# Opening and end of the two expert phases: another order of the first tiles' work, two experts' weights loaded by SyncE, a fourth landing group

## The chip, the cores and the metric

The program runs on one core of one Trainium2 chip. The metric is the device time of one execution in microseconds (us), the median of three runs. Five engines work side by side and meet only in semaphores: PE (TensorE, matrix products), DVE (VectorE), ACT (ScalarE), POOL (GpSimd) and SP (SyncE, which here only issues transfers).

## The reference

The input is 2 x 1024 tokens of 512 numbers. Three residual parts follow each other, each behind a layer norm:

```python
x = x + 0.5 * ffn(layernorm(x), ...)      # first expert phase
x = x + mamba2(layernorm(x), ...)         # Mamba2 mixer
x = x + 0.5 * ffn(layernorm(x), ...)      # second expert phase, same weights
```

with the expert part

```python
logits = x @ router_w.T                                   # 8 experts
scores, top_idx = jax.lax.top_k(logits, 2)                # each token takes two
y = einsum('eti,eid->etd', silu(x @ wg) * (x @ wu), wd)   # 512 -> 256 -> 512
out = einsum('etd,te->td', y, comb) + shared_expert(x)    # the shared one has biases
```

Only the two chosen experts of a token are computed in the kernel, and the shared expert for every token.

## The kernel before

The 2048 tokens are 16 tiles of 128 rows, which stay in SBUF as `x`. `macaron_block` calls `ffn_phase` ("ffn1"), `mamba_phase` and `ffn_phase` again ("ffn2"). The order of each engine's work is written out by hand; every wait is a semaphore count. Every matrix product is made of three, on operands that are split in a high and a low part (`in_hi`, `in_lo`, `out_hi`, `out_lo` of the weights).

An expert phase has 55 jobs of 128 rows: 16 tiles for the shared expert and 39 tiles of routed rows. Jobs 0 to 8 are shared (tiles 0 to 8), jobs 9 to 47 are routed, and jobs 48 to 54 are the shared expert's last seven tiles. One pass of the engines' `tick(g)` carries a job: on PE `inner(g)` (L897 to L901, gate and up products), `rows_h(g - 1)` (L909, transpose), `columns(g + 2)` (L869, transpose of a routed tile of `xs`) and `outer(g - 2)` (L934 to L939); on ACT `silu` (L539), `high_h` (L545) and `high_x` (L533); on DVE the product (L654), `low_h` (L658) and, for a shared job, `accumulate` into x (L666).

Ahead of the jobs stands the opening, a loop over the 16 tiles: ACT writes the normalised rows (L494), PE transposes them, ACT and DVE make the high and low part (L516, L623). For each block of four tiles PE makes the router's logits (`score`, L848), ACT copies them (`log_row`, L522), PE turns them (`log_columns`, L855), and ACT takes their low part (`low_logits`, L527). When the logits of half of the tiles are there, DVE picks the first and second expert (`rank_first`, `rank_second`, L694 to L718), PE counts the pairs (`count`, L955, L956), and DVE works out the slot of every row (`places`, the last step is the CAST at L743). That releases POOL's `scatter(half)`: 16 indirect transfers (L407) that write 8 tiles of normalised rows, each to its two slots in the HBM tensor `slots_in`. After the second half DVE's `turns` (L747 to L770) makes the tables of tiles; its first step writes `free_i`, for which SP waits. SP then zeroes the 8 tiles of rows behind the experts' last ones (L339, an address loaded by L338 for each), waits until these and all scatters have landed, and loads routed tiles into `xs` (L314).

The weights of the shared expert (t = 0) and of expert 1 (t = 1) are split by ACT (`round_in`, `round_out`) and DVE (`low_in`, L629, and `low_out`, L635), those of the others by POOL (L381, L383). There is one landing buffer for raw weights, `raw_in` (gate and up) and `raw_out`; POOL loads the next expert's into it (L366, L372, L378) when the low parts of the one before are made. Those loads stand ahead of each scatter on POOL. PE starts job 0 when the low biases are made (`low_biases`, L642), and DVE makes these behind the shared expert's `low_out`.

At the end of a phase each token's two routed results are gathered from the HBM tensor `slots_out` by indirect transfers (L417), four to a group, 32 in all, and DVE adds them to x (`combine`, L678). The first 16 are each token's earlier slot. A group lands in a place of a ring of GROUPS = 3 groups: eight tiles of `xn` and four in `raw_in`. The first three groups are gathered when all of expert 6's tiles are stored (the wait ahead of `ffn_pause`), the fourth when `combine(0)` has freed a place, and the last four when all routed results are stored (`all_stored`, L567, on ACT behind tick 50) and their places are free. DVE makes `combine(0)` and `combine(1)` behind tick 49, and one group behind each later tick.

Of the kernel before, what the change touches and what calls it, by code (L numbers as in the profile page):

```python
# [177 lines left out]
def ffn_phase(nc, phase, x, hidden, w, out, slots_in, slots_out, sem):  # L178
# [16 lines left out]
    XS, YS, GROUP, GROUPS = 3, 2, 4, 3  # L195
    BIG = 3.0e38
    ctx = ExitStack()
    with ctx:
# [58 lines left out]
        s_raw_gate, s_raw_up, s_raw_out = own("raw_gate"), own("raw_up"), own("raw_out")  # L257
        s_in, s_out = sem("in"), sem("out")
# [36 lines left out]
        def landing(n):  # L295

            i = n % (GROUP * GROUPS)
            return xn[:, HALF + i, :] if i < HALF else raw_tiles[:, i - HALF, :]
# [4 lines left out]
        def _(sp):  # L303
# [57 lines left out]
        def _(pool):  # L361
# [23 lines left out]
            def split_in(t):  # L385
                r = t % RIN
                pool.wait_ge(s_raw_gate, 16 * t + 16)
# [3 lines left out]
                pool.wait_ge(s_raw_up, 16 * t + 16)  # L391
                split(in_hi[:, r, :, UP], in_lo[:, r, :, UP], raw_in[:, 1, :, :], s_in, 4 * t + 2)
                if t <= E:
                    load_up(t + 1)

            def split_out(t):
                r = t % ROUT
                pool.wait_ge(s_raw_out, 16 * t + 16)
# [86 lines left out]
        def _(act):  # L485
# [11 lines left out]
            def round_in(t):  # L497
                for raw, cols, loaded in ((0, GATE, s_raw_gate), (1, UP, s_raw_up)):
                    act.wait_ge(loaded, 16 * t + 16)
                    act.activation(in_hi[:, t, :, cols], raw_in[:, raw, :, :], ACT.Copy).then_inc(s_round, 1)  # L500

            def round_out(t):
                act.wait_ge(s_raw_out, 16 * t + 16)
# [68 lines left out]
            for t in range(T):  # L572
# [5 lines left out]
                if t > TPB and t % TPB == 2:  # L578
                    log_row(t // TPB - 1)
                if t == 3:  # L580
# [6 lines left out]
                if t == HALF + 3:  # L587
                    low_logits(0)
# [11 lines left out]
        def _(dve):  # L600
# [24 lines left out]
            def low_in(t):  # L625
                for i, (raw, cols, loaded) in enumerate(((0, GATE, s_raw_gate), (1, UP, s_raw_up))):
                    dve.wait_ge(loaded, 16 * t + 16)
# [4 lines left out]
            def low_out(t):  # L632
                dve.wait_ge(s_raw_out, 16 * t + 16)
# [160 lines left out]
            for t in range(T):  # L794
# [10 lines left out]
                if t == HALF + 3:  # L805
# [27 lines left out]
        def _(pe):  # L833
# [126 lines left out]
            for t in range(T):  # L960
# [3 lines left out]
                if t > TPB and t % TPB == 2:  # L964
                    score(t // TPB - 1)
                if t == HALF + 6:
# [1269 lines left out]
```

## Time and profile before

| What | Value |
|---|---|
| median of the runs | 2556.05 us (2555.48, 2556.05, 2562.78) |
| the profiled execution | 2566.84 us, its span 2565.1 us |
| PE, DVE, ACT, POOL busy | 90%, 67%, 56%, 57% of the span |
| first phase, mixer, second phase | 0 to about 379, to about 2187, to the end |
| granted TensorE clock, mean | 0.955 of full speed |

All times in the rows are microseconds from the span's start, in one profiled execution. A row of a timeline says when an instruction (or a run of equal ones, xN) began, how long it took, its engine, line, operation and operands, and in brackets how long its engine had stood idle before and which engine's result ended that. "remote" in such a bracket is a releaser that no instruction of the profile explains at that moment. A row of a table by windows gives the length of the stretch, the busy time and the number of instructions of PE, PEld (weight loads), DVE, ACT and POOL, the granted clock and the share of the transfer engines. The second expert phase has the same pattern as the first, some 2179 us later.

### The profile page before, as it was taken

To read this page: it belongs to the slowest core of one execution; us is meant where nothing else is said; L and a number is where in the kernel's file an instruction comes from. 1 tells how busy PE (TensorE), PEld (TensorE's weight loads), DVE (VectorE), ACT (ScalarE), POOL (GpSimd) and SP (SyncE) were. 2 spreads that over 40 slices of the span, in tenths; PEclk is the share of its full clock that TensorE was granted. 3 is DMA by queue.
4 is the path that set the end of the run, shared out by engine and by line. 5 is a ranking of instruction groups with operands and counts; after the bars stand their busy time and mean duration, and the time that the engine had idled before them with its cause. 6 is when DMAs were issued, how large, how long until landed. Compare 5 with 4: busy or idle time off the path is not lost. (4 is left out here: it accounts for less than half of the span.)

```text
span 2565.1 us, 44170 instructions
## 1 busy us (share of the span) xinstructions
PE 2307.5 (90%) x11910; PEld 1795.9 (70%) x11910; DVE 1726.1 (67%) x3568; ACT 1431.7 (56%) x2891; POOL 1474.4 (57%) x1306
## 2 busy tenths in 40 slices
PE   5799876899999999999878999999999998579987
PEld 3677664677777777777656777777777776367765
DVE  6422266687878787878867878777888886742225
ACT  5133324667767676767536767677776764513331
POOL 2866331566666666666416666666666664286623
PEclk8899987999999999999889999999999999789998
DMA  8655331343344334433204434343333331266534
GB/s 332 227 175 160 126 105 35 100 103 86 86 96 103 90 86 95 105 88 86 68 12 100 104 89 90 91 106 86 90 106 86 86 94 29 83 226 177 161 120 164
DMA packets 204905, 285.33 MB, mean 111 GB/s; under 512 B 16288, under 2 KB 148458, under 8 KB 204816
## 3 DMA queue, kind: packets, MB, share of 16 engines
q1 hardware_dynamic: 185936, 219.18, 31.3%
q0 software_dynamic: 18880, 65.02, 8.3%
q8 instruction: 48, 0.79, 0.1%
q14 instruction: 41, 0.34, 0.0%
HBM read 225.43 MB, written 58.72 MB: 111 GB/s over the span
## 5 line engine op out<-in xcount | busy, mean ns | idle before, releaser
L1297 POOL TENSOR_TENSOR mamba_mix<-mamba_mix,mamba_scores 128x512 f32<-128x512 f32 x256 | 331.0, 1293 | 278.4 <-ACT mamba_mix L1481 278.4
L1959 PE MATMUL mamba_p_proj<-mamba_xt_lo,mamba_in_hi 128*128 128x512 f32 x1056 | 464.0, 439 | 21.1 <-DVE mamba_bc L1670 13.0
L1960 PE MATMUL mamba_p_proj<-mamba_xt_hi,mamba_in_hi 128*128 128x512 f32 x1056 | 417.3, 395 | 0.0
L1961 PE MATMUL mamba_p_proj<-mamba_xt_hi,mamba_in_lo 128*128 128x512 f32 x1056 | 416.8, 395 | 0.0
L1477 ACT ACTIVATE mamba_mix<-mamba_cum_l,mamba_cum_g 128x128 f32<-128x128 f32 x1024 | 324.6, 390 | 0.0
L1665 DVE SCALAR_TENSOR_TENSOR mamba_xs<-mamba_p_proj,mamba_taps,mamba_xs 128x511 f32<-128x511 f32 (+2 forms) x384 | 285.6, 744 | 38.5 <-ACT mamba_xs L1411 29.4
L1291 POOL TENSOR_TENSOR mamba_xend<-mamba_xdt,mamba_to_end_g 128x512 f32<-128x512 f32 x128 | 160.6, 1255 | 216.7 <-DVE mamba_xdt L1723 216.7
L1696 DVE TENSOR_TENSOR mamba_total<-mamba_p_out,mamba_total 128x512 f32<-128x512 f32 x256 | 177.0, 692 | 149.9 <-PE mamba_p_out L1995 145.4
L654 DVE TENSOR_TENSOR ffn_h<-ffn_p_gu,ffn_sil 128x256 f32<-128x256 f32 x110 | 46.9, 426 | 339.8 <-ACT ffn_sil L539 318.7
L1959 PEld LDWEIGHTS mamba_p_proj<-mamba_xt_lo,mamba_in_hi 128*128 128x128 f32 x1056 | 202.0, 191 | 77.2 <-DVE mamba_bc L1670 13.5
L1961 PEld LDWEIGHTS mamba_p_proj<-mamba_xt_hi,mamba_in_lo 128*128 128x128 f32 x1056 | 200.7, 190 | 45.3
L1960 PEld LDWEIGHTS mamba_p_proj<-mamba_xt_hi,mamba_in_hi 128*128 128x128 f32 x1056 | 201.9, 191 | 40.0
L539 ACT ACTIVATE ffn_sil<-ffn_p_gu 128x256 f32<-128x256 f32 x110 | 42.4, 385 | 332.4 <-PE ffn_p_gu L901 237.6
L2042 PE MATMUL mamba_p_y<-mamba_bc,mamba_state 128*128 128x128 f32 x1024 | 169.8, 289 | 56.9 <-POOL mamba_mix L1297 27.2
L1993 PE MATMUL mamba_p_out<-mamba_out_lo,mamba_g_hi 128*128 128x512 f32 x512 | 210.6, 411 | 9.6 <-issue 6.0
L2042 PEld LDWEIGHTS mamba_p_y<-mamba_bc,mamba_state 128*128 128x128 f32 x1024 | 141.3, 193 | 109.3 <-issue 72.5
L1309 POOL TENSOR_TENSOR mamba_decayed<-mamba_state,mamba_exp_last_g 128x256 f32<-128x256 f32 x256 | 166.7, 651 | 87.6 <-DVE mamba_state L1746 87.6
L1442 ACT ACTIVATE mamba_g_hi<-mamba_zs,mamba_norm_w 128x512 fp32r<-128x512 f32 x128 | 92.3, 724 | 201.3 <-DVE mamba_zs L1684 194.7
L1995 PE MATMUL mamba_p_out<-mamba_out_hi,mamba_g_lo 128*128 128x512 f32 x512 | 204.2, 399 | 0.0
L1994 PE MATMUL mamba_p_out<-mamba_out_hi,mamba_g_hi 128*128 128x512 f32 x512 | 204.2, 399 | 0.0
L1282 POOL TENSOR_TENSOR mamba_square_sum<-mamba_square_sum,mamba_zs 128x512 f32<-128x512 f32 x128 | 170.8, 1334 | 27.5 <-ACT mamba_zs L1465 27.2
L2051 PE MATMUL mamba_p_st<-mamba_xend,mamba_b_rows 128*128 128x256 f32 x512 | 182.2, 438 | 0.0
(335 smaller groups left out, 5493.3 us busy)
## 6 DMA issues: line engine op xcount, KB each, us to landing
mamba_cum_l<-mamba_cum_rows SPq DMA_DIRECT2D x128, 512.0 KB, 6.0
mamba_rise<-mamba_exp_rows SPq DMA_DIRECT2D x256, 128.0 KB, 5.5
ffn_xs<-slots_in SPq DMA_DIRECT2D x78, 256.0 KB, 2.6
slots_out<-ffn_y SPq DMA_DIRECT2D x78, 256.0 KB
mamba_raw_x<-in_t SPq DMA_DIRECT2D x34, 512.0 KB, 7.3
mamba_raw_z<-in_t SPq DMA_DIRECT2D x32, 512.0 KB, 8.0
mamba_raw_out<-out_t SPq DMA_DIRECT2D x32, 512.0 KB, 3.7
slots_out<-ffn_xs SPq DMA_DIRECT2D x1, 9984.0 KB
```

The source lines that it names most:

```text
L1297: pool.tensor_tensor(mix[:, c % 2, :, :], mix[:, c % 2, :, :], scores[:, b * CPB + c, :].unsqueeze(1).broadcast_to([P, GH, P]), ALU.mult). ...
L1477: ins = act.activation(mix[:, c % 2, h, :], cum_l[:, c // 2, h, c % 2 * P:(c % 2 + 1) * P], ACT.Relu, bias=cum_g[:, b * CPB + c, h:h + 1], ...
L1665: dve.scalar_tensor_tensor(dst[:, i:BLK], p_proj[:, ct, 0:BLK - i], tap[:, 0, j:j + 1], dst[:, i:BLK], ALU.mult, ALU.add).then_inc(s_conv, 1)
L1696: dve.tensor_tensor(total[:, tile, :], p_out[:, t % 2, :], total[:, tile, :], ALU.add).then_inc(s_acc, 1)
L1959: pe.matmul(bank, in_hi[:, piece, kk, :], xt_lo[:, kk, c], start=(kk == 0), stop=False)
L1960: pe.matmul(bank, in_hi[:, piece, kk, :], xt_hi[:, kk, c], start=False, stop=False)
L1961: last = pe.matmul(bank, in_lo[:, piece, kk, :], xt_hi[:, kk, c], start=False, stop=(kk == KT - 1))
L1993: pe.matmul(p_out[:, t % 2, :], g_hi[:, ct, c], out_lo[:, ct, :], start=(ct == 0), stop=False)
L1994: pe.matmul(p_out[:, t % 2, :], g_hi[:, ct, c], out_hi[:, ct, :], start=False, stop=False)
L1995: last = pe.matmul(p_out[:, t % 2, :], g_lo[:, ct, c], out_hi[:, ct, :], start=False, stop=(ct == CT - 1))
L2042: pe.matmul(p_y[:, c % 2, 1, ct, :], state[:, 2 * ct:2 * ct + 2, :].rearrange("p h d -> p (h d)"), bc[:, 1, s:s + P], start=True, stop=True)
L2051: pe.matmul(p_st[:, 0:GC], b_rows[:, b * CPB + c, :], xend[:, c, :, :].rearrange("p h d -> p (h d)"), start=True, stop=True).then_inc(s_st, 1)
```

## The change

Four edits, all in `ffn_phase`; the mixer is not touched.

1. The first half is ranked earlier. `score(1)` stands at tile 9 of PE's loop instead of 10, `log_row(1)` at 8 instead of 10, `low_logits(0)` at 9 instead of 11, `rank_first(0)` and `rank_second(0)` at 9 and 10 instead of 11, `places(0)` at 12 instead of 13, `count(0)` at 13 instead of 14. The shared expert's `low_in(0)` moves from tile 7 to tile 13, behind these, and its `low_out(0)` and the low biases from tile 9 to behind the loop.
2. Expert 1's split moves: ACT's `round_in(1)` and `round_out(1)` stand behind ticks 2 and 3 instead of ahead of tick 0; DVE's `low_in(1)` behind `turns`, and `low_out(1)` behind tick 3.
3. The raw weights of experts 1 and 2 are loaded by SP, ahead of its zeroed rows, with semaphores of their own, and POOL's two scatters stand one behind the other.
4. GROUPS is 4. The fourth landing group lies in the buffer of `in_hi` that expert 6 used. 16 gathers stand in the middle of the phase and 16 at its end, `combine(0)` stands behind tick 48, one group behind each later tick, and `all_stored` behind tick 49.

```diff
-    XS, YS, GROUP, GROUPS = 3, 2, 4, 3
+    XS, YS, GROUP, GROUPS = 3, 2, 4, 4
...
+            if i < HALF + GROUP:
+                return raw_tiles[:, i - HALF, :]
+            return in_hi[:, (E - 2) % RIN, i - HALF - GROUP, :].bitcast(F32)
+
+        def landed_gate(t):
+
+            return (s_early_gate, 16 * t) if t in (1, 2) else (s_raw_gate, 16 * max(t - 1, 1))
...
+            for t in (1, 2):
+                for raw, src, gone, n, landed in ((raw_in[:, 0, :, :], w["wg"], s_in, 4 * t - 2, s_early_gate),
+                                                  (raw_in[:, 1, :, :], w["wu"], s_in, 4 * t, s_early_up),
+                                                  (raw_out[:, :, :], w["wd"], s_out, 2 * t, s_early_out)):
+                    sp.wait_ge(gone, n)
+                    sp.dma_start(raw, src[t - 1].rearrange("(k p) i -> p k i", p=P)).then_inc(landed, 16)
             sp.wait_ge(s_zero, 1)
             sp.wait_ge(s_free, 1)
...
-            load_gate(1)
-            load_up(1)
-            load_out(1)
             scatter(0)
-            load_gate(2)
-            load_up(2)
-            load_out(2)
             scatter(1)
...
-            round_in(1)
             log_row(T // TPB - 1)
             low_logits(1)
-            round_out(1)
             for g in range(JOBS):
                 tick(g)
-                if g == LAST + 2:
+                if g == 2:
+                    round_in(1)
+                if g == 3:
+                    round_out(1)
+                if g == LAST + 1:
                     all_stored()
...
-                if t == 7:
+                if t == HALF + 1:
+                    rank_first(0)
+                if t == HALF + 2:
+                    rank_second(0)
+                if t == HALF + 4:
+                    places(0)
+                if t == HALF + 5:
                     low_in(0)
-                if t == HALF + 1:
-                    low_out(0)
-                    low_biases()
-                if t == HALF + 3:
-                    rank_first(0)
-                    rank_second(0)
-                if t == HALF + 5:
-                    places(0)
-            low_in(1)
+            low_out(0)
+            low_biases()
             rank_first(1)
             rank_second(1)
             tick(0)
             places(1)
-            low_out(1)
             tick(1)
             tick(2)
             turns()
+            low_in(1)
             tick(3)
+            low_out(1)
             order_pairs()
...
-                if g == LAST + 1:
-                    combine(0)
-                if g > LAST:
+                if g >= LAST:
                     combine(g - LAST)
...
-                if t > TPB and t % TPB == 2:
+                if t in (TPB + 2, 2 * TPB + 1, 3 * TPB + 2):
                     score(t // TPB - 1)
-                if t == HALF + 6:
+                if t == HALF + 5:
                     pe.wait_ge(s_const, 16)
                     count(0)
```

On POOL, in the opening, before (a row is line, operation, output and inputs, shape, and how many alike):

```order
L447 IOTA ffn_starts 128x8
L366 DMA ffn_raw_in<-wg 128x4x256
L372 DMA ffn_raw_in<-wu 128x4x256
L378 DMA ffn_raw_out<-wd 128x2x512
L407 DMA slots_in<-ffn_xn,ffn_slot 18304x512 x16
L366 DMA ffn_raw_in<-wg 128x4x256
L372 DMA ffn_raw_in<-wu 128x4x256
L378 DMA ffn_raw_out<-wd 128x2x512
L407 DMA slots_in<-ffn_xn,ffn_slot 18304x512 x16
L381 TENSOR_TENSOR ffn_in_hi<-ffn_raw_in,ffn_one 128x4x256
```

And now (L428 is L407, L402 and L404 are L381 and L383):

```order
L468 IOTA ffn_starts 128x8
L428 DMA slots_in<-ffn_xn,ffn_slot 18304x512 x32
L402 TENSOR_TENSOR ffn_in_hi<-ffn_raw_in,ffn_one 128x4x256
L404 TENSOR_TENSOR ffn_in_lo<-ffn_raw_in,ffn_in_hi 128x4x256
L387 DMA ffn_raw_in<-wg 128x4x256
```

The six loads of two experts' weights have left POOL, and its 32 indirect transfers follow each other. On SP, behind the zeroing of the tensors, the queue before:

```order
L331 DMA slots_in<-ffn_xs 128x7x512
L333 DMA slots_out<-ffn_xs 128x39x512
L338 TENSOR_LOAD ffn_free_i
L338 ISA x2
L339 ISA
L339 DMA slots_in<-ffn_xs 128x512
```

And now:

```order
L346 DMA slots_in<-ffn_xs 128x7x512
L348 DMA slots_out<-ffn_xs 128x39x512
L355 DMA ffn_raw_in<-wg 128x4x256
L355 DMA ffn_raw_in<-wu 128x4x256
L355 DMA ffn_raw_out<-wd 128x2x512
L355 DMA ffn_raw_in<-wg 128x4x256
L355 DMA ffn_raw_in<-wu 128x4x256
L355 DMA ffn_raw_out<-wd 128x2x512
L359 TENSOR_LOAD ffn_free_i
L359 ISA x2
L360 ISA
L360 DMA slots_in<-ffn_xs 128x512
```

The six loads stand between the zeroing and the first of the 8 zeroed tiles of rows, in a queue that goes in order; the last three wait for expert 1's low parts. On DVE, around the last step of the first half's slots, before:

```order
L739 TENSOR_REDUCE ffn_slot_f<-ffn_ranking 128x8
L736 TENSOR_TENSOR ffn_ranking<-ffn_pick,ffn_place 128x64
L741 TENSOR_REDUCE ffn_slot_f<-ffn_ranking 128x8
L743 CAST ffn_slot<-ffn_slot_f 128x2x8
L623 TENSOR_TENSOR ffn_in_lo<-ffn_p_dn,ffn_in_hi 128x4x128 x2
L629 TENSOR_TENSOR ffn_in_lo<-ffn_raw_in,ffn_in_hi 128x4x256 x2
L709 TENSOR_TENSOR ffn_ranking<-ffn_p_lg,ffn_ranking 128x64
```

And now:

```order
L760 CAST ffn_slot<-ffn_slot_f 128x2x8
L640 TENSOR_TENSOR ffn_in_lo<-ffn_p_tj,ffn_in_hi 128x4x128
L646 TENSOR_TENSOR ffn_in_lo<-ffn_raw_in,ffn_in_hi 128x4x256 x2
L640 TENSOR_TENSOR ffn_in_lo<-ffn_p_dn,ffn_in_hi 128x4x128 x2
L652 TENSOR_TENSOR ffn_out_lo<-ffn_raw_out,ffn_out_hi 128x1024
L659 TENSOR_TENSOR ffn_bias_in<-ffn_y,ffn_bias_in 1x512
L659 TENSOR_TENSOR ffn_bias_out<-ffn_y,ffn_bias_out 1x512
L726 TENSOR_TENSOR ffn_ranking<-ffn_p_lg,ffn_ranking 128x64
```

The weights' low parts between the two rankings were expert 1's (L629); now they are the shared expert's (L646, L652) with the two biases, and expert 1's stand some 50 instructions further on, behind `turns`.

## Rows read from the trace of the kernel before

**Rows 1.** Table by windows: a stretch of the opening.
```profile
75.00:100.00 25.00, 12.91 (x51) 9.80 (x49) 11.95 (x45) 1.41 (x5) 20.02 (x21) 0.78 0.90 326
```

**Rows 2.** Timeline of POOL in the opening: start, us, engine, line, operation.
```profile
53.23 1.07 POOL L407 DMA_INDIRECT slots_in<-ffn_xn,ffn_slot  x1 [9.07 <-DVE ffn_slot L743]
54.60 1.54 POOL L407 DMA_INDIRECT slots_in<-ffn_xn,ffn_slot  x1 [0.30 <-issue]
...
65.42 1.38 POOL L407 DMA_INDIRECT slots_in<-ffn_xn,ffn_slot  x1 [0.30 <-issue]
...
74.47 0.81 POOL L366 DMA_DIRECT2D ffn_raw_in<-wg  x1
...
77.08 1.03 POOL L407 DMA_INDIRECT slots_in<-ffn_xn,ffn_slot  x1 [0.30 <-issue]
...
96.36 0.97 POOL L407 DMA_INDIRECT slots_in<-ffn_xn,ffn_slot  x1 [0.30 <-issue]
```

**Rows 3.** Waits of ACT, 50 to 125: line, releaser, total us, times, longest.
```profile
ACT ffn_sil L539 <- remote: 29.3, 3, 16.3
```

**Rows 4.** Timeline of ACT, the last wait of the opening.
```profile
99.91 0.38 ACT L539 ACTIVATE ffn_sil<-ffn_p_gu 128x256 f32<-128x256 f32 x1 [16.27 <-remote]
```

**Rows 5.** Timeline of SP's queue in the opening, two windows.
```profile
77.11 7.04 SPq L339 DMA_DIRECT2D slots_in<-ffn_xs  x5
...
83.45 13.53 SPq L339 DMA_DIRECT2D slots_in<-ffn_xs  x4
...
99.97 10.11 SPq L314 DMA_DIRECT2D ffn_xs<-slots_in  x4
```

**Rows 6.** Timeline of PE: job 0, and the first routed tile.
```profile
50.40 0.50 PE L897 MATMUL ffn_p_gu<-ffn_bias_in,ffn_ones 128*128 128x512 f32 x1
...
54.19 0.41 PE L848 MATMUL ffn_p_gu<-ffn_in_lo,ffn_router_hl 128*16 128x512 f32 x1 [0.56 <-DVE ffn_in_lo L623]
...
108.98 0.60 PE L869 MATMUL ffn_p_tj<-ffn_ident,ffn_xs 128*128 128x128 f32 x4
```

**Rows 7.** Timeline of POOL, the gathers.
```profile
297.81 1.05 POOL L417 DMA_INDIRECT ffn_xn<-slots_out,ffn_ordered  x1 [0.16 <-issue]
...
367.08 0.95 POOL L417 DMA_INDIRECT ffn_xn<-slots_out,ffn_ordered  x1 [6.13 <-DVE x L678]
```

**Rows 8.** Timeline of ACT from the first gathers to the end.
```profile
299.74 0.39 ACT L539 ACTIVATE ffn_sil<-ffn_p_gu 128x256 f32<-128x256 f32 x1 [2.36 <-issue]
...
325.65 0.39 ACT L539 ACTIVATE ffn_sil<-ffn_p_gu 128x256 f32<-128x256 f32 x1 [3.74 <-PE ffn_p_gu L901]
...
330.67 0.39 ACT L539 ACTIVATE ffn_sil<-ffn_p_gu 128x256 f32<-128x256 f32 x1 [2.38 <-PE ffn_p_gu L901]
...
355.65 0.39 ACT L539 ACTIVATE ffn_sil<-ffn_p_gu 128x256 f32<-128x256 f32 x1 [8.43 <-remote]
```

**Rows 9.** Timeline of DVE in the opening.
```profile
41.95 1.22 DVE L635 TENSOR_TENSOR ffn_out_lo<-ffn_raw_out,ffn_out_hi 128x1024 fp32r<-128x1024 f32 x1
43.19 0.68 DVE L642 TENSOR_TENSOR ffn_bias_in<-ffn_y,ffn_bias_in 1x512 fp32r<-1x512 f32 x1
...
54.05 2.35 DVE L629 TENSOR_TENSOR ffn_in_lo<-ffn_raw_in,ffn_in_hi 128x1024 fp32r<-128x1024 f32 x2
...
64.73 1.23 DVE L635 TENSOR_TENSOR ffn_out_lo<-ffn_raw_out,ffn_out_hi 128x1024 fp32r<-128x1024 f32 x1
...
75.67 0.39 DVE L747 CAST ffn_free_i<-ffn_starts 1x8 int32<-1x8 f32 x1
...
81.66 0.42 DVE L654 TENSOR_TENSOR ffn_h<-ffn_p_gu,ffn_sil 128x256 f32<-128x256 f32 x1
```

**Rows 10.** The page, transfers: KB each, median us from issue to landing.
```profile
ffn_xs<-slots_in SPq DMA_DIRECT2D x78, 256.0 KB, 2.6
```

**Rows 11.** Timeline of DVE at the end of the phase.
```profile
337.57 5.38 DVE L678 SCALAR_TENSOR_TENSOR x<-ffn_xn,ffn_share,x 128x512 f32<-128x512 f32 x8
342.87 0.42 DVE L654 TENSOR_TENSOR ffn_h<-ffn_p_gu,ffn_sil 128x256 f32<-128x256 f32 x1
```

More of the change, by code:

```diff
@@ L257, in ffn_phase @@
         s_raw_gate, s_raw_up, s_raw_out = own("raw_gate"), own("raw_up"), own("raw_out")
+        s_early_gate, s_early_up, s_early_out = sem("early_gate"), sem("early_up"), sem("early_out")
         s_in, s_out = sem("in"), sem("out")
@@ L297, in landing, with landed_up, landed_out @@
             i = n % (GROUP * GROUPS)
-            return xn[:, HALF + i, :] if i < HALF else raw_tiles[:, i - HALF, :]
+            if i < HALF:
+                return xn[:, HALF + i, :]
+            if i < HALF + GROUP:
[3 more added lines that the diff above has]
+            return (s_early_gate, 16 * t) if t in (1, 2) else (s_raw_gate, 16 * max(t - 1, 1))
+        def landed_up(t):
+            return (s_early_up, 16 * t) if t in (1, 2) else (s_raw_up, 16 * max(t - 1, 1))
+        def landed_out(t):
+            return (s_early_out, 16 * t) if t in (1, 2) else (s_raw_out, 16 * max(t - 1, 1))
         block = ctx.enter_context(nc.Block())
@@ L386, in split_in @@
                 r = t % RIN
-                pool.wait_ge(s_raw_gate, 16 * t + 16)
+                pool.wait_ge(*landed_gate(t))
                 split(in_hi[:, r, :, GATE], in_lo[:, r, :, GATE], raw_in[:, 0, :, :], s_in, 4 * t)
@@ L390, in split_in @@
                     load_gate(t + 1)
-                pool.wait_ge(s_raw_up, 16 * t + 16)
+                pool.wait_ge(*landed_up(t))
                 split(in_hi[:, r, :, UP], in_lo[:, r, :, UP], raw_in[:, 1, :, :], s_in, 4 * t + 2)
@@ L397, in split_out @@
                 r = t % ROUT
-                pool.wait_ge(s_raw_out, 16 * t + 16)
+                pool.wait_ge(*landed_out(t))
                 split(out_hi[:, r, :, :], out_lo[:, r, :, :], raw_out[:, :, :], s_out, 2 * t)
@@ L497, in round_in @@
             def round_in(t):
-                for raw, cols, loaded in ((0, GATE, s_raw_gate), (1, UP, s_raw_up)):
-                    act.wait_ge(loaded, 16 * t + 16)
+                for raw, cols, landed in ((0, GATE, landed_gate), (1, UP, landed_up)):
+                    act.wait_ge(*landed(t))
                     act.activation(in_hi[:, t, :, cols], raw_in[:, raw, :, :], ACT.Copy).then_inc(s_round, 1)
             def round_out(t):
-                act.wait_ge(s_raw_out, 16 * t + 16)
+                act.wait_ge(*landed_out(t))
                 act.activation(out_hi[:, t, :, :], raw_out[:, :, :], ACT.Copy).then_inc(s_round, 1)
@@ L577, in _ @@
                 high_l(t)
-                if t > TPB and t % TPB == 2:
+                if t in (TPB + 2, 2 * TPB, 3 * TPB + 2):
                     log_row(t // TPB - 1)
+                if t == 2 * TPB + 1:
+                    low_logits(0)
                 if t == 3:
@@ L586, in _ @@
                     round_biases()
-                if t == HALF + 3:
-                    low_logits(0)
-            round_in(1)
             log_row(T // TPB - 1)
             low_logits(1)
-            round_out(1)
             for g in range(JOBS):
                 tick(g)
-                if g == LAST + 2:
+                if g == 2:
[3 more added lines that the diff above has]
+                if g == LAST + 1:
                     all_stored()
@@ L625, in low_in @@
             def low_in(t):
-                for i, (raw, cols, loaded) in enumerate(((0, GATE, s_raw_gate), (1, UP, s_raw_up))):
-                    dve.wait_ge(loaded, 16 * t + 16)
+                for i, (raw, cols, landed) in enumerate(((0, GATE, landed_gate), (1, UP, landed_up))):
+                    dve.wait_ge(*landed(t))
                     dve.wait_ge(s_round, 3 * t + i + 1)
@@ L632, in low_out @@
             def low_out(t):
-                dve.wait_ge(s_raw_out, 16 * t + 16)
+                dve.wait_ge(*landed_out(t))
                 dve.wait_ge(s_round, 3 * t + 3)
@@ L963, in _ @@
                     pe.wait_ge(s_const, 8)
-                if t > TPB and t % TPB == 2:
+                if t in (TPB + 2, 2 * TPB + 1, 3 * TPB + 2):
                     score(t // TPB - 1)
-                if t == HALF + 6:
+                if t == HALF + 5:
                     pe.wait_ge(s_const, 16)
```

1 line of the change is left out of this document (removed).

## The prediction

> **What bounds the kernel now.** I read the 40 slices of the page first: the TensorE clock and the busy share fall at the opening, in the middle and at the end of both expert phases, and the mixer between them is untouched by the diff. So the question is what holds PE in those three places. The table by windows of the opening shows how much is there: from 75 to 100 us PE is busy for 12.91 of 25 us at a granted clock of 0.78 [rows 1]. The change can be worth at most a part of such stretches, twice.
>
> The timelines say what PE waits for. POOL issues two runs of 16 indirect transfers, 53.23 to 74.47 and 77.08 to 97.33, with 2.61 us of weight loads between them [rows 2]. While a run lasts, ACT gets PE's results late: three of its silu wait 29.3 us in all for a releaser that the profile cannot name [rows 3], and the longest ends at 99.91, 2.6 us after the last indirect transfer [rows 4]. SP's small instructions are slow in the same stretch: the first five zeroed tiles leave 1.6 us apart, the last three 4.4 us apart [rows 5]. The first routed tile reaches PE at 108.98, 9.07 us after that silu [rows 6]. Its load had been issued at 99.97, so PE's own backlog of shared jobs ended last there, and it was made by the late releases. The same shows in the middle: three ticks take 25.91 us (299.74 to 325.65) where one undisturbed tick takes 5.02, so the 12 gathers that POOL issues from 297.81 on cost 10.85 us [rows 7, 8].
>
> **The opening, part by part.** Ahead of the first half's slots, DVE loses the shared expert's low parts and the biases: 2.35 (the shared expert's twin of the row at 54.05), 1.22 and 2 x 0.68, together 4.9 us [rows 9]. The ranking still waits for logits that PE and ACT now make among earlier tiles, so I take three quarters: scatter(0) starts at about 49.5 instead of 53.23, 3.7 earlier. The bounds are 0 (the logits are last) and 4.9.
>
> The loads between the scatters are gone, 2.6 us, if the second half's slots are there when the first run ends. Against that, two more weight splits run on DVE beside the scatter. Their price is in the rows: the transfer beside DVE's low_in takes 1.54 instead of 0.97, the one beside low_out 1.38 [rows 2, 9], so 0.57 + 0.41 = 1.0 us. The run then ends at 97.33 - 3.7 - 2.6 + 1.0 = 92.0, and by the row of the last silu PE's results are released at 94.6, 5.3 earlier.
>
> The Trainium skill speaks against this edit more strongly: "Advanced Engine Details and Errata", section GPSIMD Details, says that GpSimd and VectorE share an SBUF interface and conflict where a VectorE instruction has two SBUF inputs, as these subtractions have. If GpSimd stood still for all of them, the two new ones would cost 2.35 + 1.22 = 3.6 us instead of 1.0, the opening would lose 2.6 us in each phase, and the sum below would be 2558.8. The trace agrees that there is a conflict but makes it small, 0.57 and 0.41 us, and I stay with the rows.
>
> What is moved is not free. Job 0 of PE waits for the biases' low parts, and these now come behind the slots: 49.5 + 2.35 + 1.22 + 1.36 = 54.4, and three low rows of tiles that the order puts between them, 0.5 each, make it 56. Before, it started at 50.40 [rows 6]. PE has nothing to do in those 5.6 us. That is one tick of 5.02 more to be made good after the release. So I take -5.3 + 5.0 = -0.3 us for the opening by PE's path. Bounds: -5.3, if PE would have stood waiting in the run anyway, and +5.0, if the release does not come earlier.
>
> SP's path must not be later than that. Its first zeroed tile waits for the last weight load, and this for expert 1's low_out behind tick 3. `turns` ends where the product stands now, 81.66 [rows 9]; low_in (2.35), tick 3 and low_out (1.23) make it 86, and the first zeroed tile 87 instead of 77.11. At the slow pace until the run ends (one tile), and six at 1.6, the last one is issued at 101; the routed loads follow some 3 us later, at 104, as they did before (96.98 to 99.97) [rows 5], and the first must land ahead of PE's first routed tile, 94.6 + 9.1 + 5.0 = 108.7. A load lands 2.6 us after its issue [rows 10], so at 106.6: it is hidden, with a cover of 2.1 us. Queued behind it are all routed loads and the stores of results; without that cover each us is paid in full. Behind low_out on DVE waits only `order_pairs`, which the gathers need 200 us later. ACT's rounding of expert 1 behind ticks 2 and 3 lies in idle time, since ACT waits 29.3 us there [rows 3].
>
> **Middle and end.** Four gathers move from the end of the phase to the middle. A gather of the middle cost 10.85 / 12 = 0.9 us, so four more cost 3.6 at that price; at the end, 16 in place of 20 give the same back if they cost the same there. The last four were issued at 367.08 [rows 7], and whether the end waited for them no row decides. I take 0 for the exchange, with 3.6 on both sides as its ends. DVE's two groups at once, 5.38 us, put the product of one tick at 342.87 [rows 11], where the silu of that tick was done at about 341.1 (330.67 + 2 x 5.02 + 0.39) [rows 8]: 1.8 us late. One group a tick earlier removes that. I take half, 0.9, because the silu at 355.65 is held up again by 8.43 us [rows 8], which may hide it. Where the fourth landing group lies, expert 6's weights are used up by then.
>
> **The sum.** Per phase -0.3 + 0 - 0.9 = -1.2 us, twice -2.4. Made against the profiled execution's 2566.84 (span 2565.1 and 1.7 around it) that is 2564.4. The median of the runs shown is 10.8 us lower, so 2553.6. A measurement of this kernel tells 0.3%, or 7.7 us, from no change: 2548.4 to 2563.7 counts as the same.
>
> **Rivals.**
>
> 1. The release is what counts (faster). In the run PE's results come late whatever PE does, so a start 5.6 us later is lost in waiting, and the end of the scatter sets the phase: -5.3 - 0.9 in each, -12.4, 2543.6. For it: 29.3 us of waiting of ACT [rows 3], and PE busy for half of the window [rows 1]. Against it: jobs do get through during the run, three silu in it.
>
> 2. The second half's ranking falls into the first run (slower). PE's logits of the last block stand behind job 0; they began at 54.19, 1 us into the run [rows 6], and would now end at 56 + 3.2 (job 0) + 2, at about 61.3, 12 us into it. Ranking and slots took at most 8.3 us (56.40 to 64.73) [rows 9], so scatter(1) follows without a gap only if the logits are there by 70.8 - 8.3 = 62.5: 1.2 us of cover, against releases that are late by up to 16.27 in a run [rows 4]. If they wait for the run's end, 70.8 + 2.6 = 73.4, scatter(1) runs from about 80.4 to 100.7, 3.4 later than before. With the dearer gathers of the middle not given back at the end, +3.4 + 3.6 - 0.9 = 6.1 per phase, +12.2, 2568.2. It decides as soon as PE's release is late by more than those 1.2 us. Against it: the releases come late one by one, three times in two runs [rows 3], and not all at a run's end.
>
> 3. SP's queue ends last (slower). If the zeroed tiles leave at the slow pace for longer, 4.4 us each from 87, the routed loads begin at about 121 instead of 104, and 15 us of it pass the cover of 2.1 in each phase: 2553.6 + 30 = 2584. In between, 8 us per phase make 2570. Against it: the pace is slow only within POOL's run, which ends at 92.
>
> 4. The change doesn't do what it says: the ranking waits for the logits, scatter(0) starts where it did, and only the 2.6 us of loads stand against a later job 0. Then -2.6 + 1.0 (splits) + 5.0 (tick) - 0.9 = +2.5 per phase, 2561.
>
> **How the numbers follow.** Forecast 0.37 (0.06 faster, 0.28 same, 0.03 slower, by its bounds), its own range 2546 to 2561. Rival 1 0.27, all but 0.01 of it faster. Rival 2 0.22, of which 0.03 within the same. Rival 3 0.06, slower. Rival 4 0.08, 0.06 of it the same. That makes faster 0.32, same 0.38, slower 0.30. The range from 2540 to 2572 leaves out the far side of rival 1 (the bounds of scatter(0) and the gathers at their best) and the far sides of rivals 2 and 3, about 0.2 in all.
>
> **What would show it.** The first indirect transfer at 49 to 50 and 32 of them in a row, the last one over at 92: the ranking and the loads. A gap of several us in the middle of them, filled by a DVE that waits for PE's logits: rival 2. PE's job 0 at 56: the price of the low parts. The first routed tile on PE at 108 to 109 is the forecast, near 104 rival 1, beyond 112 rival 2, or rival 3 if PE waits there for a routed load. In the middle 16 gathers in a row, with three to four ticks that lose 11 to 15 us; at the end, 16 gathers in a row and DVE's groups one by one. I am wrong if the mixer's time changes, or if the opening of the second phase does not repeat the first's.

## The result, and the profile after

| | before | after |
|---|---|---|
| median | 2556.36 us (2555.16 to 2562.78, 8 runs) | 2583.56 us (2580.06 to 2588.30, 7 runs) |
| profiled execution, its span | 2566.84, 2565.1 us | 2579.59, 2577.8 us |
| mean granted TensorE clock | 0.955 | 0.952 |

The change makes the kernel 27.2 us slower: a ratio of 1.0101, 95% interval [1.0089, 1.0113]. The forecast was 2553.6, with a range up to 2572. The time lies beyond it, near the far end of rival 3.

The two profiled spans differ by only 12.7 us, because the profiled execution of before was 10.5 us above its median and that of after 4.0 below. A second profile of the unchanged kernel (before_again, span 2554.7) has the first routed tile on PE at 103.61, not at 108.98 [rows 6]. The comparison below uses it where that matters.

POOL in the opening of after, a timeline (start, us, engine, line, operation, and in brackets the idle time before and its end):

```profile
48.61 1.08 POOL L428 DMA_INDIRECT slots_in<-ffn_xn,ffn_slot  x1 [39.51 <-DVE ffn_slot L760]
49.99 2.07 POOL L428 DMA_INDIRECT slots_in<-ffn_xn,ffn_slot  x1 [0.30 <-issue]
52.37 1.99 POOL L428 DMA_INDIRECT slots_in<-ffn_xn,ffn_slot  x1 [0.30 <-issue]
...
70.04 0.97 POOL L428 DMA_INDIRECT slots_in<-ffn_xn,ffn_slot  x1 [0.30 <-issue]
76.07 0.97 POOL L428 DMA_INDIRECT slots_in<-ffn_xn,ffn_slot  x1 [5.05 <-DVE ffn_slot L760]
...
96.28 0.97 POOL L428 DMA_INDIRECT slots_in<-ffn_xn,ffn_slot  x1 [0.31 <-issue]
```

The first run starts 4.6 us earlier than in [rows 2], and the last transfer ends at 97.25, where it ended before. A gap of 5.05 us between the two runs has taken the gain: DVE's slots of the second half came late. DVE says why:

```profile
63.61 0.23 DVE L726 TENSOR_TENSOR ffn_ranking<-ffn_p_lg,ffn_ranking 128x64 f32<-128x64 f32 x1 [8.78 <-ACT ffn_ranking L542]
...
73.13 0.29 DVE L743 TENSOR_TENSOR_SCAN ffn_upto<-ffn_resets,ffn_p_tl 128x64 f32<-128x64 f32 x1 [5.69 <-remote]
...
80.86 0.15 DVE L764 CAST ffn_free_i<-ffn_starts 1x8 int32<-1x8 f32 x1
...
89.92 1.22 DVE L652 TENSOR_TENSOR ffn_out_lo<-ffn_raw_out,ffn_out_hi 128x1024 fp32r<-128x1024 f32 x1
```

It waits 8.78 us for logits that stand behind PE's job 0, then 5.69 us for PE's counts. PE had these done at 68.00:

```profile
67.81 0.19 PE L971 MATMUL ffn_p_tl<-ffn_both,ffn_ones 128*128 128x64 bf16 x1
```

DVE's step waits for this count alone, and began 5.1 us behind it. So the result was there and its release came late. The tables start at 80.86 instead of 75.67 [rows 9], and expert 1's `low_out` ends at 91.14. SP waits for that:

```profile
87.63 0.37 SPq L355 DMA_DIRECT2D ffn_raw_in<-wg  x1
...
91.17 0.37 SPq L355 DMA_DIRECT2D ffn_raw_out<-wd  x1
93.26 11.73 SPq L360 DMA_DIRECT2D slots_in<-ffn_xs  x8
110.34 10.00 SPq L329 DMA_DIRECT2D ffn_xs<-slots_in  x5
```

Expert 2's loads stand ahead of the zeroed tiles, these leave 16 us later than before, and the first routed load leaves at 110.34 instead of 99.97 [rows 5], 5.35 us after the last zeroed tile. PE, and the last late silu of ACT:

```profile
54.88 0.79 PE L912 MATMUL ffn_p_gu<-ffn_bias_in,ffn_ones 128*128 128x512 f32 x1 [4.35 <-DVE ffn_bias_out L659]
...
113.90 0.66 PE L884 MATMUL ffn_p_tj<-ffn_ident,ffn_xs 128*128 128x128 f32 x4 [1.54 <-DMA ffn_xs<-slots_in]
```

```profile
97.61 0.38 ACT L554 ACTIVATE ffn_sil<-ffn_p_gu 128x256 f32<-128x256 f32 x1 [12.78 <-remote]
```

PE waits 1.54 us for the routed load; without that it would have been there at 112.4. So two things are late at once against before_again: SP's queue by 10.0 us (110.34 for 100.32), and PE's own shared jobs by 8.8 (112.4 for 103.6). The second phase repeats it: from SP's first load of the phase to the first routed tile 104.56 us (2193.34 to 2297.90) against 94.25 in before_again, again 10.3 more. Twice 10.3 is 20.6 of the 23.1 us between the spans of after and before_again.

### The profile page after: what moved, and what is told of

The parts are those of the page before. It is cut to its first block and busy times, and to the rows that moved or that the text cites. A ratio compares the mean times of both kernels' runs of the same rounds, so it can differ in the third digit from the quotient of the medians.

```text
span 2577.8 us, 44175 instructions
## 1 busy us (share of the span) xinstructions
PE 2305.0 (89%) x11910; PEld 1793.4 (70%) x11910; DVE 1727.0 (67%) x3568; ACT 1432.0 (56%) x2891; POOL 1468.7 (57%) x1294
```

## The experiments

All ratios are against runs of the kernel before on the same chip, with 95% intervals. Chips differ by up to 10 us in the median of before, so the ratio is what to compare.

**Theories.** H: PE's results reach ACT and DVE late as long as POOL's indirect transfers go on without a break; PE gets through as many shared jobs as it had done ahead of a run, and as the breaks let through. J: PE's later job 0 costs the time. S: SP's queue ends last. L: the landing groups cost it.

**landing4_only**

```diff
-    XS, YS, GROUP, GROUPS = 3, 2, 4, 3     # in before; with after's landing(), combine and all_stored
+    XS, YS, GROUP, GROUPS = 3, 2, 4, 4
```

> The kernel before with the fourth edit alone (GROUPS 4, combine(0) behind tick 48, all_stored behind tick 49). Theory O (the 27 us come from the opening): within 4 us of before, 2553 to 2561. Theory L (the landing groups cost it: 16 gathers in the middle, and ACT waits for the last stores one tick earlier): the traces of after show +2.1 in the middle and +1.5 at the end of a phase, so at least +7, 2563; if all 27 us are here, 2583.

Measured 1.002 [1.001, 1.003], some 5 us. The fourth group costs a little and is not the 27 us. Its opening is that of before, and its first routed tile stands at 102.75.

**after_landing3**

```diff
-    XS, YS, GROUP, GROUPS = 3, 2, 4, 4     # in after; combine and all_stored as before
+    XS, YS, GROUP, GROUPS = 3, 2, 4, 3
```

> The kernel after with the fourth edit undone (GROUPS 3 as before). Theory O: 2580 to 2584, no change against after. Theory L: 2576 if the cost is what the traces show, 2556 if it is all here.

Measured 1.0089 [1.0064, 1.0114], at the lower end of the interval of after. The opening is that of after. But in this profile PE was ready at 106.84, a job earlier than in after, and then waited 7.31 us for the first routed load. So either of the two can end last, and the tile stands at 114 in both:

```profile
114.15 1.12 PE L886 MATMUL ffn_p_tj<-ffn_ident,ffn_xs 128*128 128x128 f32 x4 [7.31 <-DMA ffn_xs<-slots_in]
```

**after_zero_first**

```diff
-            for t in (1, 2):
+            for t in (1,):
                 ...                              # expert 1's loads, then the zeroed tiles, then:
+            for t in (2,):
                 ...
             sp.wait_ge(s_tab, 1)
```

> The kernel after with SP's 8 zeroed tiles put ahead of expert 2's three weight loads (they wait only for the slots' tables, at 81 us in the trace of after, instead of for expert 1's low parts, at 91). Theory S (SP's queue ends last: the routed loads leave at 110.3 instead of 100.0, and PE waits 1.5 us for the first): the routed loads leave some 10 us earlier; 1.5 us per phase at least, 2580, and up to 10 per phase, 2563, if PE is earlier in the runs without that wait. Theory R (PE's shared jobs, late by the second half's ranking, end last): 2580 to 2584.

Measured 1.0071 [1.0049, 1.0093]: 8 us less than after by the point estimates, though the intervals overlap. The routed loads leave 6.7 us earlier, and PE no longer waits for them, yet it comes to the first one only 1.0 us earlier:

```profile
83.41 17.10 SPq L360 DMA_DIRECT2D slots_in<-ffn_xs  x8
...
103.68 30.57 SPq L329 DMA_DIRECT2D ffn_xs<-slots_in  x8
```

```profile
112.89 0.60 PE L890 MATMUL ffn_p_tj<-ffn_ident,ffn_xs 128*128 128x128 f32 x4
```

In the second phase nothing is gained at this place: 104.55 us (2186.01 to 2290.56) against the 104.56 of after. So these profiles do not show the 8 us at the first routed tile. Theory S can be a part at most; behind SP's queue stands PE's backlog.

**after_score_first**

```diff
-            pe.wait_ge(s_bias, 6)
-            tick(0)
             score(T // TPB - 1)
             log_columns(T // TPB - 1)
+            pe.wait_ge(s_bias, 6)
+            tick(0)
```

> The kernel after with PE's logits of the last block ahead of job 0 instead of behind it; PE stands idle there anyway (4.35 us, waiting for the biases' low parts). Theory R (rival 2: the second half's ranking falls behind job 0 and into POOL's first run, so that POOL stands 5.05 us between its runs): the gap goes, the last scatter ends at about 92 instead of 97.3, 5 us per phase, 2573. Theory S: SP's queue does not move with it unless the tables do; 2580 to 2584.

Measured 1.0284 [1.0253, 1.0314], 2623.61 where 2573 was expected. The gap between POOL's runs did go, 32 transfers in a row, over at 92.0, as the sum had wanted it for the change itself. But the first routed tile came to PE at 134.35, though job 0 began only 2.1 us later than in after (56.96). From this run came theory H.

**sp_loads_only**

```diff
-            load_gate(1)
-            load_up(1)
-            load_out(1)
             scatter(0)
-            load_gate(2)
-            load_up(2)
-            load_out(2)
             scatter(1)                        # in before; SP loads both, as in after
```

> The kernel before with the third edit alone: SP loads the weights of experts 1 and 2, POOL's 32 indirect transfers stand in a row, and the ranking, the low parts and the landing groups stay as before. Expert 1's low parts are ready at 66 us, so SP's loads are out of the way before its zeroed tiles. Theory H (PE's results come late as long as POOL's transfers go on without a break, and the 2.6 us of loads between the runs were such a break): PE does fewer shared jobs until the run ends; the run ends 2.6 us earlier and the time is at least 10 us longer, 2561 or more on the chip of the runs so far. Theory of the prediction's sum (the loads cost POOL 2.6 us and nothing hangs on their place): 2.6 us per phase less at best, 2546 to 2551.

Measured 1.0165 [1.0124, 1.0206], some 46 us by the medians. ACT, then PE:

```profile
99.47 0.38 ACT L550 ACTIVATE ffn_sil<-ffn_p_gu 128x256 f32<-128x256 f32 x1 [29.23 <-remote]
```

```profile
129.10 0.60 PE L880 MATMUL ffn_p_tj<-ffn_ident,ffn_xs 128*128 128x128 f32 x4
```

One wait of 29.23 us in the place of waits of at most 16.27 [rows 4], and it ends 3.9 us after the run's last instruction. PE's product for this silu was over at 72.32, 27 us earlier:

```profile
71.92 0.40 PE L912 MATMUL ffn_p_gu<-ffn_in_hi,ffn_in_lo 128*128 128x512 f32 x1
```

The silu waits for that product and for DVE's of two jobs before, which was over at 66.83. The 2.6 us of loads that the prediction booked as a gain were PE's break. A second cost hangs on it. DVE's `order_pairs`, which stands behind tick 3, now runs after the release, beside POOL's weight splits:

```profile
101.67 2.35 DVE L788 TENSOR_TENSOR ffn_ranking<-ffn_pick,ffn_gap 128x128 f32<-128x128 f32 x1
104.06 0.29 DVE L790 TENSOR_REDUCE ffn_part<-ffn_ranking 128x16 f32<-128x128 f32 x1
104.38 2.72 DVE L788 TENSOR_TENSOR ffn_ranking<-ffn_pick,ffn_gap 128x128 f32<-128x128 f32 x1
```

```profile
101.50 2.38 POOL L400 TENSOR_TENSOR ffn_in_lo<-ffn_raw_in,ffn_in_hi 128x1024 fp32r<-128x1024 f32 x1
```

The two-operand steps take 2.35 and 2.72 us; ahead of the release, in after, the same ones take 0.29 (91.46 and 92.11). From its first step to its last `order_pairs` takes 15.0 us instead of 4.1 (91.07 to 95.13), and PE's next job waits 9.83 us for DVE behind it. Against before_again the first routed tile is 25.5 us later. Three shared jobs more are open at the release, 5.0 us each, and with this wait that makes 24.9.

**sp_loads_break**

```diff
+                        if (2 * t + k + 1) in (16,):       # sp_loads_only, in the scatter
+                            pool.wait_ge(s_scat, 16 * (2 * t + k + 1))
```

> The third edit alone (SP loads the weights of experts 1 and 2), which took 46 us more than before, and one wait: POOL starts the second scatter only when the first 16 transfers have landed. Theory H (the lost break between POOL's two runs is the whole cost of that edit; PE's results wait for the end of a run): back to before within 0.4%, a ratio of 0.996 to 1.004, although POOL's last transfer ends 2 to 5 us later than without the wait. Rival (the loads on SP cost it, by their place in SP's queue or by their traffic): the ratio stays near 1.017.

Measured 1.0056 [1.0037, 1.0075]: a wait of 2.13 us gives two thirds of the loss back.

```profile
76.93 0.97 POOL L424 DMA_INDIRECT slots_in<-ffn_xn,ffn_slot  x1 [2.13 <-issue]
```

```profile
99.75 0.38 ACT L552 ACTIVATE ffn_sil<-ffn_p_gu 128x256 f32<-128x256 f32 x1 [21.07 <-remote]
```

The rest stays: a silu waits 21.07 us in the second run, and the first routed tile is at 113.15, two jobs later than in before_again. So H holds for most of it, though its range (up to 1.004) was missed. Jobs come through whole, at 5 us each. This break let one job through (a silu at 76.85), the loads let two through (76.92 and 77.46 in before_again). A possible reason is that the second job's product was over at 76.92, as the next run began, and in before_again at 77.14, 0.45 us ahead of it; no run tests that.

**before_drain8**

```diff
+                        if (2 * t + k + 1) % 8 == 0 and (2 * t + k + 1) % T != 0:
+                            pool.wait_ge(s_scat, 16 * (2 * t + k + 1))
```

> The kernel before; POOL waits, after the eighth transfer of each scatter, until the eight have landed. Two pauses of some 2 to 3 us more per phase on POOL, so the last scatter ends some 5 us later. Theory H: releases were late from about 10 us into a run; with runs of 10 us the three long waits of ACT (29.3 us) mostly go, PE has its shared jobs done when the scatter ends, and the time falls by 0 to 5 us per phase, 2541 to 2551. Rival (the end of the scatter sets the routed start): 5 us per phase more, 2561.

Measured 1.0031 [1.0011, 1.0051]. Waits of ACT from 50 to 135 (line, releaser, total, times, longest), and PE:

```profile
ACT ffn_sil L541 <- remote: 6.3, 1, 6.3
```

```profile
109.13 1.11 PE L871 MATMUL ffn_p_tj<-ffn_ident,ffn_xs 128*128 128x128 f32 x4 [15.47 <-DMA ffn_xs<-slots_in]
```

The late releases fall from 29.3 us [rows 3] to 6.3, as H says, and PE stands ready 15.47 us before the first routed tile. But the two pauses end the scatter at 103.8, so the routed loads are now late instead, as the rival had it. The mechanism held, the forecast of a gain did not.

**before_gather4 and before_mid4**

```diff
+                pool.wait_ge(s_got[n % GROUPS], 16 * GROUP * (n // GROUPS + 1))   # before_gather4, every group
+                if n < GROUPS:                                                   # before_mid4 instead
+                    pool.wait_ge(s_got[n], 16 * GROUP)
```

> The kernel before; POOL waits after each group of four gathers until they have landed. 8 pauses of 2 to 3 us per phase. Theory H: the middle loses less than the 10.85 us that 12 gathers in a row cost, and the end loses less as well: 5 to 15 us per phase less, 2521 to 2541. Rival (each gather costs 0.9 us whatever its neighbours): the middle stays, the end is later by the pauses: 2551 to 2561.

> The kernel before; POOL waits for the landing of each group of four gathers in the middle of the phase alone, not at its end. With pauses everywhere the middle lost no time in the trace (six silu from 299.15 to 324.36, 5.04 us each), but the end waited for the gathers. Theory H: the 10.85 us of the middle go and the end stays as it is, up to 10 us per phase, a ratio of 0.992 to 0.996. Rival (the end waits longer for what the middle saves): 0.998 to 1.001.

Measured 0.9981 [0.9959, 1.0002] and 0.9922 [0.9902, 0.9942]. Two silu of before_mid4 in the middle, with two more between them, where the three ticks of [rows 8] took 25.91 us:

```profile
292.10 0.39 ACT L541 ACTIVATE ffn_sil<-ffn_p_gu 128x256 f32<-128x256 f32 x1 [2.45 <-PE ffn_p_gu L903]
...
307.30 0.39 ACT L541 ACTIVATE ffn_sil<-ffn_p_gu 128x256 f32<-128x256 f32 x1 [2.28 <-issue]
```

Three ticks take 15.20 us. With pauses at the end too (before_gather4) the gathers themselves became late, and the time came out near what the rival said. With pauses in the middle alone, 18 to 20 us are gained in the timed runs (18.4 by the medians, 0.78% by the ratio), close to twice the 10.85 us of [rows 8]. So the late releases are no property of the profiled execution alone. Their size differs from one execution to another: in before_again the same three ticks took 22.71 us.

**after_breaks and best2**

```diff
+                        if (2 * t + k + 1) in (8, 16, 24):     # after_zero_first, in the scatter
+                            pool.wait_ge(s_scat, 16 * (2 * t + k + 1))
+                if n < GROUPS:                                 # best2 too, with three landing groups
+                    pool.wait_ge(s_got[n], 16 * GROUP)
```

> The kernel after, with SP's zeroed tiles ahead of expert 2's loads (ratio 1.007 by itself), and POOL waits for the landing after the transfers 8, 16 and 24 of the 32. Theory H: with runs of 10 us PE's shared jobs pass freely; they begin at 55 and take 5 us each, so the first routed tile is on PE at about 100 to 105 against 109 in before, and with the dearer middle and end of four landing groups (+5 us) the ratio is 0.996 to 1.002. Rival (job 0's later start and SP's queue carry the loss): 1.005 to 1.008.

> The one above with three landing groups as in before and with POOL's waits after each group of four gathers in the middle. Theory H: 5 us per phase less than the one above by the middle's stalls, 2.5 by the landing groups: a ratio of 0.988 to 0.995, faster than both kernels. Rival: 1.000 to 1.005.

Measured 1.0044 [1.0027, 1.0061] and 0.9945 [0.9925, 0.9965]. In after_breaks PE stands ready at 101.9, 11 us earlier than in after_zero_first, though job 0 starts no earlier, at 56.06. That is H's forecast for PE. Then it waits for the routed tile, whose scatter the pauses put off:

```profile
107.15 1.11 PE L892 MATMUL ffn_p_tj<-ffn_ident,ffn_xs 128*128 128x128 f32 x4 [5.30 <-DMA ffn_xs<-slots_in]
```

So the time fell between the ranges of H and of the rival. best2 came out in H's range, but not below before_mid4 (0.9922): the gain is that of the pauses in the middle.

**after_low0_back**

```diff
+                if t == 7:
+                    low_in(0)
                 if t == HALF + 1:
+                    low_out(0)
+                    low_biases()
                     rank_first(0)
...
-                if t == HALF + 5:
-                    low_in(0)
-            low_out(0)
-            low_biases()
```

> The kernel after with the shared expert's low parts and the low biases back ahead of the first half's ranking, so that PE's job 0 starts at about 50 as before; scatter(0) starts some 4 us later than in after, at about 53. Theory J (the later job 0 costs a tick in each phase): 5 us per phase less than after, about 2567 on this chip against about 2577 for after. Rival Q (SP's queue, with expert 2's loads ahead of the zeroed tiles, ends last): it hangs on expert 1's low parts behind tick 3, which come as much earlier as the ticks do; 2567 to 2577 and the routed loads still leave after 105.

Measured 1.0261 [1.0215, 1.0307], some 40 us above after, where J and Q both forecast a gain or no change. The run does not test J: job 0 still began at 54.39, because PE had waited for the first half's ranking ahead of it (`count(0)`), and the gap between the runs was down to 1.23 us, near to after_score_first. It is one more case of some 32 transfers in a row.

**before_late_job0**

```diff
                 if t == HALF + 1:
                     low_out(0)
-                    low_biases()
...
+            low_biases()
             low_in(1)
             rank_first(1)
```

> The kernel before with the low biases alone moved behind the opening's loop, ahead of expert 1's low parts: PE's job 0 starts at about 55 instead of 50.4, the second half's logits come behind it as in after, and POOL's loads and SP's queue stay. Theory H: the second half's ranking falls into POOL's first run and the scatter of the second half starts 3 to 5 us later, but POOL's runs keep a break; the first routed tile 3 to 5 us later, a ratio of 1.002 to 1.004. Theory J (the later job 0 is most of the loss): 1.006 to 1.010.

Measured 1.008 [1.006, 1.0101]. J's number came true, not H's: job 0 begins 3.9 us later than in before_again (54.79 against 50.91), POOL's transfers keep their two runs and their break (the first begins 1.2 us earlier, the last 0.5), and the first routed tile is 10 us later:

```profile
54.79 0.56 PE L897 MATMUL ffn_p_gu<-ffn_bias_in,ffn_ones 128*128 128x512 f32 x1 [4.42 <-DVE ffn_bias_out L642]
```

```profile
113.56 0.60 PE L869 MATMUL ffn_p_tj<-ffn_ident,ffn_xs 128*128 128x128 f32 x4
```

The silu that waits longest is that of the fifth job, as in after (97.61); in before_again the seventh is released at 100.29:

```profile
96.86 0.38 ACT L539 ACTIVATE ffn_sil<-ffn_p_gu 128x256 f32<-128x256 f32 x1 [15.14 <-remote]
```

So the late job 0 alone brings PE's backlog of after, two jobs, and most of its loss. H had the mechanism and priced it at one job.

**before_again**: no edit.

> The kernel before, unchanged, for a second profile. If the profile of before that the prediction was made from was an unusual execution: first routed tile on PE at 102 to 104, as in the two runs with the same opening (102.75 and 104.03), and a span near 2555. If it was usual: 108 to 109 and a span near 2565.

Measured 1.0005 [0.9994, 1.0015], span 2554.7. Its silu and PE's first routed tile:

```profile
88.93 0.39 ACT L539 ACTIVATE ffn_sil<-ffn_p_gu 128x256 f32<-128x256 f32 x1 [8.04 <-remote]
100.29 0.38 ACT L539 ACTIVATE ffn_sil<-ffn_p_gu 128x256 f32<-128x256 f32 x1 [9.53 <-remote]
```

```profile
103.61 0.60 PE L869 MATMUL ffn_p_tj<-ffn_ident,ffn_xs 128*128 128x128 f32 x4
```

One more job got through in the second run, at 88.93, where [rows 4] shows a single wait of 16.27 up to 99.91. That one job is the 5.4 us by which the profile that I had was late. Of six profiles with the opening of before, four have the tile at 102.75 to 104.03 (landing4_only, before_mid4, before_mid4_tail8, before_again) and two at 108.61 and 108.98 (before_gather4 and the first one), and the spans of these two are 10 us and more above the medians of their kernels.

**before_mid4_tail8**

```diff
+                if n in (0, 1, 2, 4):
+                    pool.wait_ge(s_got[n % GROUPS], 16 * GROUP * (n // GROUPS + 1))
```

> The kernel before with POOL's waits in the middle (ratio 0.992 by itself) and one more wait at the end of the phase, after the first eight gathers there. Theory H: the silu that waited 5.57 and 5.20 us at the end come earlier; the gathers end 2 to 3 us later, and DVE's adding is the bound behind them, so 0 to 3 us per phase less: 0.990 to 0.992. Rival (the end waits for the gathers): 0.993 to 0.995.

Measured 0.992 [0.9903, 0.9937], 2530.03 against 2551.03 us: the same as before_mid4. Both beat both kernels, by 20 us and by over 40.

## Why the prediction was wrong, step by step

- **The first routed tile of before, 108.98.** The sum's reference. It was one execution; in four profiles of six it is 102.8 to 104.0, where the routed load (issued at 100.32 in before_again) and PE's jobs end together. The prediction saw that its profile was 10.8 us above the median and subtracted this as a constant. It was the place in question itself, 5.4 us in the first phase and 6.0 in the second. Every cover that I worked out in the opening was too wide by that much.
- **scatter(0) at 49.5.** Right in kind: 48.61, 4.6 us earlier, by nearly the whole 4.9.
- **POOL's conflict with DVE, 1.0 us for two splits.** Undersized: beside the moved low parts two transfers took 2.07 and 1.99 us, 2.1 more than 0.97 each. That lies between my rows and the 3.6 us of a GpSimd that stands still. The Trainium skill ("Advanced Engine Details and Errata", GPSIMD Details) says that GpSimd conflicts with VectorE instructions that have two SBUF inputs; the trace agrees, with these 2.1 us. The gap after the first run hid it.
- **The last transfer over at 92.** Failed, 97.25, by rival 2's mechanism: the logits behind job 0 and the late count. Where it was made to come true (after_score_first: 92.0), the kernel was far slower.
- **The loads between the scatters, a gain of 2.6.** The sign was wrong. Alone they cost 46 us, because their place was PE's break (sp_loads_only).
- **Job 0 at 56, one tick, made good by the earlier release: -0.3.** The term that failed most: the first routed tile came 10.3 us later in each phase, not 0.3 earlier. Job 0 came at 54.88, but the release did not come earlier, and a start 3.9 us later costs 10 us by itself (before_late_job0), two ticks: of the jobs that are open when a run begins, fewer come through before its end. I had priced PE's time; what counts is how many jobs are through when the releases stop.
- **SP hidden, with a cover of 2.1 us.** Failed: the routed loads left at 110.34, not at 104, since `turns` and expert 1's low parts hang on PE's first jobs, which I had left where they were. Moving the zeroed tiles ahead gave 8 us by the point estimates, of which the profiles show 1.0 and 0 at the first routed tiles of the two phases. SP's slow pace, which rival 3 assumed, was not the cause: the 8 zeroed tiles took 11.73 us.
- **The middle 0, the end -0.9.** Small and of the wrong sign: some 5 us more for both phases (landing4_only). The delay that I wanted to remove did go: in the tick of [rows 11] the product now begins 0.42 us behind the start of its silu (345.80, 346.22), where it began 2.19 behind (340.68, 342.87). But it gained nothing. ACT now waits for the last stores ahead of that silu, which costs it nothing (it comes 5.01 us behind the one before), and the 16 gathers of the end start behind that wait, at 345.98:

```profile
345.51 0.20 ACT L582 ACTIVATE ffn_root<-ffn_var 128x1 f32<-128x1 f32 x1 [2.09 <-DMA slots_out<-ffn_y]
345.80 0.39 ACT L554 ACTIVATE ffn_sil<-ffn_p_gu 128x256 f32<-128x256 f32 x1
```

With 16 gathers in a row in the middle, its three ticks took 27.97 us in after and 26.46 in landing4_only, against 25.91 [rows 8] and 22.71 (before_again); at the end of after a silu waits 13.64 us, the longest in [rows 8] is 8.43. That points to the longer rows of gathers, but how the 5 us divide is not settled.

- **The rivals.** Rival 1 fell: the earlier start of the run gave nothing. Rival 2 had the right mechanism and the wrong consequence, since the gap that it foresaw was a break for PE and saved more than it cost (without it, in after_score_first, the ratio is 1.0284). Rival 3 had a right place and a wrong cause, and its time (2584) came near the measured one only by adding up other things. Rival 4 did not happen.

The parts do not add: 1.0165 for the loads, 1.008 for a late job 0 and 1.002 for the landing groups stand against 1.0101 for all. The gap of 5.05 us that the late ranking opens between POOL's runs is again a break, and gives back a part or all of what the moved loads cost; how much, no run shows by itself. The late job 0 and the landing groups alone come to 1.010. How the 1.0101 divides between job 0 and SP's queue stays open: PE stood ready at 112.4 in after and at 112.9 without SP's delay, but at 106.8 in after_landing3, where SP's queue then held it until 114.15. SP's delay alone is worth about 0.3% by the point estimates, and the intervals overlap.

## What to carry to other kernels

Look at what a small instruction between two long runs of transfers lets through before moving it as a cost. Where one engine's results are held up for the length of another's run, count the jobs that are done when it begins, and break the run where nothing waits for its end: pauses in the middle gathers gave 0.8%, pauses in the opening of before cost 0.3%, as there the end of the run was next on the path. And when a profiled execution stands above the median, ask for the stretch that holds the difference before it is subtracted.

## What the runs showed of the hardware

While POOL issues indirect transfers one behind the other, PE's results reach ACT and DVE late: the count of after by 5.1 us, a product of sp_loads_only by 27 us. PE itself mostly runs on with what it has (in sp_loads_only its next product begins at 73.98). But in before_again the product that begins at 93.86 takes 9.7 us, where the one before took 3.1, with gaps of up to 1.60 us that no engine explains, and part of it at 0.63 us an instruction instead of 0.39. With four transfers and a wait for their landing, ticks stay at 5.0 to 5.1 us. With eight, the late waits of the opening's silu are 6.3 us (before_drain8) and 11.6 (after_breaks); with two runs of 16, 29.3 and 29.1 (the two profiles of before); with 32 in a row 34.7 (sp_loads_only), 29.23 of them in a single wait that ends 3.9 us after POOL's last transfer instruction (95.58). The ratios show that the timed runs have these waits too. Which path in the chip is held up, no run here shows. And DVE and POOL slow each other both ways: a DVE subtraction of 128 x 1024 f32 from two SBUF operands stretched a POOL transfer beside it by 0.4 to 1.1 us (in after one at 89.89, beside the `low_out` of expert 1, was not stretched: 0.97), and a DVE step of 0.29 us took 2.35 to 2.72 us beside POOL's weight splits.
